# A fused two-layer kernel on one core: the residual's statistics, a layer norm and the scan products at other places of a software-pipelined round

**Trace summary.** The page is one execution under the profiler, slowest core; times in us unless marked ns, Lnnn a source line. Parts: engine busy times, 40 slices in busy tenths (PEclk is TensorE's granted clock), DMA queues, the critical chain, the costliest instruction groups (busy, mean ns, idle before and its releaser), DMA issues.

```text
span 661.3 us, 8906 instructions
## 1 busy us (share of the span) xinstructions
PE 503.0 (76%) x2551; PEld 398.4 (60%) x2551; DVE 420.8 (64%) x1202; ACT 371.3 (56%) x736; POOL 323.9 (49%) x410
## 2 busy tenths in 40 slices
PE   3665889898989898784765896899968996886500
PEld 1644667686868687563644674688747885664300
DVE  3929789887887886677221388766654664564333
ACT  3255565848484845550311475598965984765404
POOL 0233743536353535553873061377000677777774
PEclk9677799989898987796756798999998997897855
DMA  7033506151415050400112555499736785664252
GB/s 241 24 121 99 202 15 210 28 192 46 155 33 185 18 201 9 145 1 16 46 47 87 177 160 161 145 290 304 237 128 223 245 252 164 183 203 138 72 171 80
DMA packets 31904, 90.16 MB, mean 136 GB/s; under 512 B 6752, under 2 KB 7232, under 8 KB 30480
## 3 DMA queue, kind: packets, MB, share of 16 engines
q1 hardware_dynamic: 26864, 79.23, 36.9%
q0 software_dynamic: 4992, 10.36, 4.7%
HBM read 65.82 MB, written 30.82 MB: 146 GB/s over the span
## 4 chain that ended last, share of the span: by engine, by line
PE 41%; POOL 21%; DVE 14%; issue 14%; ACT 7%; DMA 2%; SPq 0%; DVEq 0%; POOLq 0%; ACTq 0%
POOL y_back L1842 9%; PE ps L933 5%; PE ps L415 4%; PE ps L417 3%; PE ps L416 3%; DVE acc L1381 3%; PE ps L839 3%; ACT x L598 2%; POOL xs L1855 2%; PE ps L871 2%; PE ps L1058 2%; POOL rstdln L590 2%; PE ps L860 2%; PE ps L1055 2%; PE ps L857 2%
## 5 line engine op out<-in xcount | busy, mean ns | idle before, releaser
L1833 POOL DMA_INDIRECT x_sorted<-x,pos x64 | 62.9, 983 | 51.8 <-DVE le L70 24.6
L1842 POOL DMA_INDIRECT y_back<-z,did x44 | 43.9, 999 | 64.5 <-DVE z L1601 51.8
L1640 DVE TENSOR_TENSOR x_lo<-acc,x_hi 128x512 fp32r<-128x512 f32 x60 | 41.2, 686 | 41.9 <-ACT x_hi L1287 41.9
L598 ACT ACTIVATE x<-x,shiftln,rstdln 128x128 f32<-128x128 f32 x80 | 32.8, 483 | 56.6 <-POOL shiftln L592 56.6
L1381 DVE SCALAR_TENSOR_TENSOR acc<-raw,convw_sb,acc 128x512 f32<-128x512 f32 x72 | 57.5, 801 | 6.5 <-ACT raw L1151 5.2
L415 PE MATMUL ps<-wst,stage 128*128 128x512 f32 x120 | 52.2, 435 | 0.0
L417 PE MATMUL ps<-wst,stage 128*128 128x512 f32 x120 | 49.5, 412 | 0.0
L416 PE MATMUL ps<-wst,stage 128*128 128x512 f32 x120 | 49.3, 411 | 0.0
L933 PE MATMUL ps<-Wu_sb,h 128*128 128x128 f32 x256 | 42.8, 318 | 4.9 <-DVE h L1495 4.9
L933 PEld LDWEIGHTS ps<-Wu_sb,h 128*128 128x128 f32 x256 | 37.4, 222 | 9.6 <-DVE h L1495 6.4
L1287 ACT ACTIVATE x_hi<-ps,bsel 128x512 fp32r<-128x512 f32 x60 | 42.4, 707 | 0.0
(11 more groups left out here) (279 smaller groups left out, 1535.4 us busy)
## 6 DMA issues: line engine op xcount, KB each, us to landing
stage<-w_split SPq DMA_DIRECT2D x60, 512.0 KB, 4.9
w_split<-wst SPq DMA_DIRECT2D x8, 1024.0 KB, 10.2
xg<-x_sorted SPq DMA_DIRECT2D x30, 264.0 KB, 3.3
x_sorted<-in_pad SPq DMA_DIRECT2D x6, 1056.0 KB, 8.7
rows<-decay_rows SPq DMA_DIRECT2D x8, 512.0 KB, 4.9
y_back<-z SPq DMA_DIRECT2D x9, 256.0 KB, 3.2
wraw<-in_w1T SPq DMA_DIRECT2D x8, 256.0 KB, 9.0
wraw<-in_w2T SPq DMA_DIRECT2D x8, 256.0 KB, 9.5
```

Of the source, the lines that this page charges most:

```text
L598: ins = nc.scalar.activation(x[:, c, :], x[:, c, :], ACT.Identity, scale=stats[k][t % len(stats[k])][2][:, c:c + 1], bias=shift[k][t % len ...
L1640: V.tensor_tensor(h1_lo[i], h1[i], h1_hi[i].bitcast(F32), ALU.subtract).then_inc(s_hlo, 1)
L1833: L.indirect_dma_start(xs_d[b][:, :], bass.IndirectOffsetOnAxis(ap=pos[b][:, k, c:c + 1], axis=0), x3[b][:, c, :], None).then_inc(s_scat, 16)
L1842: L.indirect_dma_start(ys_d[b][:, :], bass.IndirectOffsetOnAxis(ap=did[n % RD][:, c:c + 1], axis=0), ysb[n % RY][:, c, :], None).then_inc( ...
```

**Starting point.**

- time, median of 3 runs: 665.43 us (661.15 to 667.54)
- the profiled execution: time, span: 662.99 us, 661.3 us
- PE busy: 503.0 us (76% of the span)
- DVE busy: 420.8 us (64%)
- ACT busy: 371.3 us (56%)
- POOL busy: 323.9 us (49%)
- granted TensorE clock, mean: 0.851
- chain that ended last: PE 41%, POOL 21%, DVE 14%, issue 14%, ACT 7%

**Task.**

```python
x = _layernorm(x + ssd_mixer(x))      # Mamba2: in-projection, causal conv of 4 taps, chunked scan, gate, out-projection
x = _layernorm(x + dense_moe(x))      # top-2 softmax gates, 8 experts of 64 hidden units, all computed
x = _layernorm(x + linear_attn(x))    # (x Wq x^T) x, no softmax
x = _layernorm(x + sparse_moe(x))     # top-2 of 8 experts, 128 -> 512 -> 128, relu

# dense_moe
h = relu(einsum('td,edb->teb', xf, Wd) + bd)
y = 0.5 * (einsum('teb,ebd->ted', h, Wu) + bu)
out = einsum('te,ted->td', gates, y)
```

**Change tried.** Places in the round's tables.

Four edits. PE issues the scan's transposes and products (SSD 2) ahead of the gate's last two broadcasts (MOE 8). ACT issues the second layer norm (TAIL 0) ahead of two of the dense experts' relus (MOE 4). VectorE's second residual sum (MOE 10) moves from its fifth group into the sixth, and the statistics that were a part of their own (MOE 11) follow it in the same part. What is urgent in VectorE's weave changes: MOE 10 and MOE 2 come in, MOE 11 and SSD 4 go out; MOE 2 (the router's first step) moves to the sixth group too.

```diff
 PE_ROUND = (
     ((SSD, 0, 1), (SSD, 7, 2), (MOE, 6, 3), (SSD, 1, 1)),
     ((MOE, 7, 3), (FRONT, 0, 0)),
-    ((MOE, 8, 3), (SSD, 2, 1), (FRONT, 1, 0)),
+    ((SSD, 2, 1), (MOE, 8, 3), (FRONT, 1, 0)),
...
 ACT_ROUND = (
...
     ((MOE, 3, 2), (FRONT, 4, 0)),
-    ((MOE, 4, 2), (TAIL, 0, 3), (FRONT, 5, 0)),
+    ((TAIL, 0, 3), (MOE, 4, 2), (FRONT, 5, 0)),
     ((MOE, 5, 2), (TAIL, 1, 3), (FRONT, 6, 0)),
 )
 DVE_ROUND = (
...
     ((SSD, 3, 1), (FRONT, 2, 0)),
-    ((SSD, 4, 1), (MOE, 10, 3), (FRONT, 3, 0), (MOE, 2, 2)),
-    ((MOE, 11, 3), (SSD, 5, 1), (FRONT, 4, 0), (MOE, 3, 2)),
+    ((FRONT, 3, 0), (SSD, 4, 1)),
+    ((MOE, 10, 3), (SSD, 5, 1), (MOE, 2, 2), (FRONT, 4, 0), (MOE, 3, 2)),
     ((FRONT, 5, 0), (MOE, 4, 2)),
     ((SSD, 6, 1), (MOE, 5, 2), (TAIL, 1, 3)),
 )
...
-URGENT = ((MOE, 11), (SSD, 0), (SSD, 1), (SSD, 2), (SSD, 3), (SSD, 4), (SSD, 5), (SSD, 6), (TAIL, 1))
+URGENT = ((MOE, 10), (MOE, 2), (SSD, 0), (SSD, 1), (SSD, 2), (SSD, 3), (SSD, 5), (SSD, 6), (TAIL, 1))
...
                     st.inc(V.tensor_tensor(x2[:], ps4[5], x1[b][:], ALU.add))
                     yield
-                elif k == 11:
-                    s_ln["ln2"][0].begin(t, LN_RES)
                     yield from ln_stats(dve, "ln2", t, x2)
```

**Forecast.** PE, busy 30.88 of 33.80 us, mostly sets the rounds' pace; about -0.4 us in each of six full rounds (-2.4 us), plus the norm's 2.0 us perhaps once: -4 from 665.4, predicting 661.5 us, 8 in 10 between 650 and 671.

**After the run.** New time over old: 1.0072, so slower.

| | before | after |
|---|---|---|
| median of 20 runs | 664.88 us | 668.13 us |
| range | 657.9 to 672.17 us | 665.22 to 672.2 us |
| profiled execution: time, span | 662.99 us, 661.3 us | 666.57 us, 664.8 us |
| mean granted TensorE clock | 0.851 | 0.847 |

The change made the kernel slower: the ratio is 1.0072, with a 95% interval of 1.0051 to 1.0093. The forecast was 661.5 us.

A forecast was written before the change was run, and what follows sets the result against it.

The forecast's parts named there:

- The term for VectorE: VectorE, each full round: residual's sum about 1 us later, statistics perhaps 0.5 us later and the gate product with them; +0.3 us.
- The term for PE's second group: PE, each full round: with scan products first, the 0.43 us wait for the experts' multiply falls away; -0.4 us.
- The term for the norm: ACT's norm starts about 2.0 us sooner; out-projection awaits POOL's gate product, so 0.3 us per full round, perhaps 2.0 once at end.
- The way to the other side: Rounds: later sum and statistics delay gate product 0.6 us or more, lengthening PE's lower-clock stretch; 1.2 us in eight rounds, 675 us.

**Why the prediction was wrong.**

The prediction said 661.5 us, a little faster; the change made the kernel slower by 0.72%. The mean granted clock hardly moved (0.851 to 0.847), and that hides the story: the change holds a gain and a larger loss, both for the most part in TensorE's clock. That the time still lies within 1% of before, as the forecast held likeliest, is luck: two effects that it had not priced nearly cancel.

**The main cause.** The second residual's sum on VectorE was put behind the conv taps, with which the scan's states were now woven. It reads the PSUM bank that the scan's output products on PE write next, so PE waited for it, 9.2 us in five full rounds (a round runs from one start of the first residual's sum to the next), where it had not waited for it at all. In the second of these rounds PE was busy for 1.65 of the 4.00 us up to the products and then ran for 7.40 us at a granted clock of 0.54. With the whole change but the sum back ahead of the taps, the states urgent and the statistics a part of their own, the kernel took 648.42 us, 0.9798 of the time before. With PE's and ACT's new orders it took 0.9782 of it, and with the sum's move alone added to these 1.0287; in that last run the sum also stood behind the router's first step, and PE waited 16.2 us for it.

How the loss divides can be read off the windows of the five full rounds. The whole change takes 174.63 us with PE busy for 157.14 us; with the sum back it is 154.94 us and 141.98 us, with the same counts of matmuls. Of the 19.7 us between them 15.2 us are busy time of the same matmuls, longer at the lower clock, and only 4.5 us are time in which PE was not busy.

**The term for VectorE: the failed step.** It held that the sum would come about 1 us later and priced that at 0.3 us a round, for later statistics and a later gate product. The lateness was seen but sized too small (the sum starts 1.1 to 3.5 us after the products that it adds have ended, and before it started 0.04 us after them in the round that the prediction read), and the one who waits for the sum was missed: the prediction followed it to the statistics, and not to the PSUM bank that it empties. VectorE's part alone cost 2.4% (678.36 us), some 16 us, where the term summed to 1.8 us over six rounds. That the gate product holds PE up is so in three rounds of the whole change (PE waited 3.1 us for it), but not the cause: with the sum back PE waits for it longer, 5.9 us, and the kernel is faster.

**The term for PE's second group: the direct price right, the clock left out.** It held that a wait of 0.43 us ahead of the gate's broadcasts would fall away, worth 0.4 us a round. The wait moved rather than went: with PE's order alone PE waits 2.9 us for the same multiply ahead of the experts' output products, over five full rounds, where before it was 2.5 us at both places together. At an equal clock the round still became about as much shorter as was priced: 31.42 us in the one full round of before that ran at 1.00, and 31.06 us in the same round with PE's order alone. But PE's order alone gave 1.1% (658.31 us), about 7 us. In the round of before that began at 195.43 us PE fell to the lower clock right behind the gap at the broadcasts (1.67 of 2.10 us busy, and then 0.54 for 6.50 us). With PE's order alone four of five full rounds run at 1.00, and PE is busy for 27.9 us where two of the rounds of before needed 30.86 us; over the five its busy time fell from 153.09 to 145.51 us. The prediction had that stretch in its hands, at 0.90 as a round's mean, and used it only as a danger.

The Trainium skill, TensorE: Matmul & The Clock Gate, Part 1, section What's actually happening, says that "the default state is throttled, and activity releases the throttle". The trace agrees in the direction: 0.54 behind the stretch with 1.65 of 4.00 us busy, 1.00 again behind 7.40 us of unbroken work. The same page's table of the two states gives 1.2 and 2.4 GHz; here matmuls of 512 columns follow each other at 0.42 us in the slow stretch (154.01, 154.43) and 0.23 us in a fast one (148.22, 148.45 before).

**The term for the norm: held in a full round, open at the end.** It said that 2.0 us of earlier norm would be worth only 0.3 us a round, as the out-projection then waits for the gate product, and 2 us once more at the end. With ACT's part alone PE's wait for the norm fell from 9.8 to 1.1 us, and 5.9 us of waiting for the gate product came up; full rounds with a clock of 0.90 took 33.50 to 33.52 us, where such rounds of before took 33.77 and 33.78 us. The whole came to 0.69% (659.86 us), some 4.6 us, against about 3.8 us by these terms; that the rest came at the end, as the term said, is not shown.

**The way to the other side.** The prediction's strongest way to a slower kernel named a later sum and a longer stretch at the lower clock, for 675 us. The sign and the clock in it were right; the link was wrong, as it ran through the gate product and not through the bank.

**What stays open.** The five full rounds cost 6.6 us by the two profiles, the rounds up to the last first-residual sum 8.5 us (309.04 to 317.54), the spans differ by 3.5 us. Some 5 us came back at the start of the sparse experts: from the first to the seventh turn of a block it is 54.2 us before (361.08 to 415.31) and 49.4 us after (369.61 to 418.98), with a wait of 3.04 us ahead of the down products in the profile before that is 0.41 us after. The same stretch took 54.4 us with PE's order alone and 49.7 to 51.2 us in the five other kernels that were run, with either ACT's or VectorE's part alone among them. With one profile of each, it stays open whether that belongs to an edit or to the execution. Nor do the rows settle what decides that the clock falls. In the fourth full round of the change PE was no less busy ahead of the fall than the kernel with PE's and ACT's orders alone, which stayed at 1.00 (stretch, its length, PE's busy us; the clock is the first number behind the engines):

```profile
195.05:199.05 4.00, 3.05 (x23) 2.53 (x22) 3.78 (x12) 4.00 (x11) 1.27 (x1) 1.00 0.01 2
199.05:203.05 4.00, 3.76 (x28) 3.06 (x27) 2.81 (x9) 3.54 (x11) 2.18 (x3) 1.00 0.00 0
203.05:205.15 2.10, 2.10 (x16) 1.55 (x15) 2.10 (x9) 2.10 (x4) 2.10 (x2) 1.00 0.17 59
205.15:211.60 6.45, 6.45 (x20) 4.44 (x20) 6.31 (x17) 3.52 (x8) 3.61 (x7) 0.50 0.97 302
```

With PE's and ACT's orders alone PE was busy in the like stretches for 2.29, 3.76 and 2.10 us, and the clock behind them was 1.00. One difference is further back: in the changed kernel PE had run at 0.50 until some 14 us before this fall.

**What to carry to other kernels.**

Before an instruction is moved in an engine's order, list everyone that waits for it, those that need the buffer or the bank that it frees as much as those that need its result; here PE waited 0.3 us in five rounds for the norm that is made of the sum, and 9.2 us for the bank that the sum empties, and the sum's move alone took a kernel from 0.978 to 1.029 of the time before. A gap on TensorE is to be priced with the clock of what follows it, and by its place: an order of PE that moved a wait of 0.43 us to a later place, without making it smaller, was worth about 0.4 us in a round at an equal clock and about 7 us of the kernel, and a wait of 2.35 us was followed by 7.40 us at about half speed. Where a change is made of several moves, run them alone: together these lost 0.7%, and with the sum back ahead of the taps they gain 2%.

**What the runs showed of the hardware that was not expected.**

The same 181 matmuls of a round keep PE busy for 28.1 us or for 31 us, and the sum of PE's waits does not say which: with PE's order alone PE waits 2.9 us for the experts' multiply in five full rounds and four of them run at 1.00; before, it waited 2.5 us and only one of them did. And a small instruction of VectorE can be held as long as one of GpSimd: a step on 128x4 elements, 0.16 us elsewhere, took 1.25 us beside GpSimd's gate product and ended with it (a round of the changed kernel).

```profile
230.74 1.27 POOL L1791 TENSOR_TENSOR z<-xs,z 128x512 f32<-128x512 f32 x1 [2.13 <-DVE xs L1457]
230.78 1.25 DVE L70 TENSOR_SCALAR rasum<-rae 128x4 f32<-128x4 f32 x1
```

The Trainium skill, SBUF — State Buffer, section Who interferes with whom, says that VectorE and GpSimd share a pair of ports, and that, where a VectorE instruction runs in one of its modes with two ports, which tensor_scalar can, whoever issues first has the pair for its whole instruction and the other is blocked. The times of these two lines agree: 230.74 plus 1.27 is 232.01 us, and 230.78 plus 1.25 is 232.03 us. In which mode the step ran no row shows.
